# Asking for the zero points of a pair's down weights only when the next pair has landed

### What is the reference?

```python
def dequantize(imatrix, scales, zeros, group_size, out_dtype):
    rs = jnp.repeat(scales, group_size, axis=0)
    rz = jnp.repeat(zeros, group_size, axis=0)
    return ((imatrix.astype(rs.dtype) - rz.astype(rs.dtype)) * rs).astype(out_dtype)
...
x = _layernorm(x + attention(x, wq, wk, wv, wo))
gate_proj = dequantize(gate_w, gate_s, gate_z, 128, dt)    # 1024 x 3584
up_proj = dequantize(up_w, up_s, up_z, 128, dt)            # 1024 x 3584
down_proj = dequantize(down_w, down_s, down_z, 128, dt)    # 3584 x 1024
gate = jax.nn.silu(jnp.dot(x, gate_proj))
up = jnp.dot(x, up_proj)
x = _layernorm(x + jnp.dot(gate * up, down_proj))
```

### What was edited?

SyncE's `load_zeros(k)` gets one more wait: before it asks for rows k, the weights of pair k+1 must have landed. The last pair has no such wait. Everything else, the ring of four and the wait for a free entry among it, stays.

```diff
@@ -608,6 +608,8 @@
                 else:
                     sp.wait_ge(wo_lo_dve, len(WO_BY_DVE))
                     sp.wait_ge(wo_lo_pool, len(WO_BY_POOL))
+                if k + 1 < IT // 2:
+                    sp.wait_ge(slot_in[(k + 1) % PAIRS], 16 * ((k + 1) // PAIRS + 1))
                 rows = d["z_rows"][2 * k:2 * k + 2, :].rearrange("i n -> (i n)").unsqueeze(0).broadcast_to([P, 2 * HID])
                 sp.dma_start(z_rows[k % Z_RING], rows).then_inc(z_in[k % Z_RING], 16)
```

### Where does the old version spend its time?

The page is one execution under the profiler, slowest core; times in us unless marked ns, Lnnn a source line. Parts: engine busy times, 40 slices in busy tenths (PEclk is TensorE's granted clock), DMA queues, the critical chain, the costliest instruction groups (busy, mean ns, idle before and its releaser), DMA issues.

```text
span 319.4 us, 7194 instructions; the slowest of 8 cores (311.1 to 319.4 us)
## 1 busy us (share of the span) xinstructions
PE 291.2 (91%) x2704; PEld 225.1 (70%) x2704; DVE 253.9 (80%) x567; ACT 231.1 (72%) x519; POOL 163.6 (51%) x170
## 2 busy tenths in 40 slices
PE   7799798999979889999999999998999979999990
PEld 3467446777646554537988888887888858888880
DVE  2669969989998879857778877887797938888885
ACT  3656916465689982317799989897989849898992
POOL 4005765662477754028229685665475734657323
PEclk9999989999999999999999999999999979999997
DMA  7999622646745829899999999999999999200003
GB/s 189 309 323 304 197 51 66 148 103 189 233 108 129 128 99 174 154 191 180 207 190 183 209 178 200 198 176 207 176 195 188 204 193 213 84 2 0 2 3 131
DMA packets 18643, 51.21 MB, mean 160 GB/s; under 512 B 2264, under 2 KB 9336, under 8 KB 16760
## 3 DMA queue, kind: packets, MB, share of 16 engines
q0 software_dynamic: 2016, 22.02, 39.4%
q1 hardware_dynamic: 16160, 27.41, 31.6%
q10 hardware_dynamic: 432, 1.31, 1.3%
HBM read 69.98 MB, written 2.78 MB: 228 GB/s over the span
## 4 chain that ended last, share of the span: by engine, by line
PE 49%; DMA 27%; DVE 9%; POOL 5%; issue 4%; ACT 3%; SPq 2%; POOLq 0%; DVEq 0%
PE bank L1293 17%; PE bank L1008 11%; DMA x_space<-w 11%; DMA w_in<-z_rows 11%; PE bank L1308 8%; PE bank L1140 4%; DMA w_in<-w_first 3%; DVE w_space L1361 2%; PE bank L1091 2%; PE bank L1121 2%; POOL x_space L690 1%; SPq L563 1%; PE bank L1105 1%; DMA q_stack<-q_turned 1%; PE bank L1277 1%
## 5 line engine op out<-in xcount | busy, mean ns | idle before, releaser
L1571 DVE TENSOR_TENSOR bank<-bank,scales_in_sbuf 128x512 f32<-128x512 f32 x173 | 119.9, 698 | 30.6 <-PE bank L1293 24.5
L969 ACT ACTIVATE bank<-bank,scales_in_sbuf 128x256 f32<-128x256 f32 x318 | 129.2, 444 | 20.8 <-PE bank L1293 8.8
L1293 PE MATMUL bank<-q_stack,w_space 128*128 128x256 f16 x384 | 54.6, 276 | 0.3 <-DMA w_space<-w 0.2
L1008 PE MATMUL bank<-x_space,w_space 128*128 128x256 f16 (+1 forms) x240 | 39.1, 301 | 5.4 <-DVE w_space L1361 5.4
L1293 PEld LDWEIGHTS bank<-q_stack,w_space 128*128 128x128 f16 x384 | 37.5, 99 | 6.0 <-issue 0.4
L793 POOL CAST rope_stage<-k_stack 128x256 f16<-128x256 f32 x28 | 11.1, 396 | 58.8 <-PE bank L1308 43.0
L1293 PE MATMUL bank<-q_stack,x_space 128*128 128x256 f16 x256 | 37.1, 275 | 2.3 <-DMA x_space<-w 2.3
L1008 PEld LDWEIGHTS bank<-x_space,w_space 128*128 128x128 f16 x240 | 22.8, 99 | 18.5 <-issue 6.5
L917 ACT ACTIVATE x_space<-bank 128x512 f32<-128x512 f32 (+2 forms) x48 | 24.6, 524 | 13.6 <-PE bank L1124 8.4
L1293 PEld LDWEIGHTS bank<-q_stack,x_space 128*128 128x128 f16 x256 | 25.0, 98 | 5.9 <-issue 2.6
L690 POOL TENSOR_TENSOR w_space<-w_space,w_in 128x1024 f16<-128x1024 f16 x12 | 25.4, 2117 | 1.3 <-DMA w_in<-z_rows 1.3
(11 more groups left out here) (144 smaller groups left out, 557.4 us busy)
## 6 DMA issues: line engine op xcount, KB each, us to landing
w_space<-w POOLq DMA_DIRECT2D x6, 1536.0 KB, 34.1
w_in<-z_rows SPq DMA_DIRECT2D x14, 512.0 KB, 35.4
x_space<-w POOLq DMA_DIRECT2D x4, 1536.0 KB, 50.1
w_in<-woT SPq DMA_DIRECT2D x8, 512.0 KB, 7.0
slot_space<-w POOLq DMA_DIRECT2D x2, 1536.0 KB, 24.3
turn_space<-w POOLq DMA_DIRECT2D x2, 1536.0 KB, 30.6
x_space<-xT SPq DMA_DIRECT2D x8, 256.0 KB, 8.2
w_in<-w_late SPq DMA_DIRECT2D x8, 256.0 KB, 9.2
```

The lines of the kernel that those rows point to most:

```text
L969: last = nc.scalar.activation(part, part, ACT.Copy, scale=by[:, half:half + 1])
L1008: return nc.tensor.matmul(out, lhs(a, kt), rhs(c, kt), start=(begins and kt == 0 and n == 0), stop=(kt == KT - 1 and n == len(PARTS) - 1), ...
L1293: last = nc.tensor.matmul(halves[chain(i)][:, half, :], weights(i)[:, half * HID + g * P:half * HID + (g + 1) * P], x1s[a][:, g, :], start ...
L1571: nc.vector.tensor_tensor(halves[b], halves[b], over_tokens(by), ALU.mult).then_inc(dve_took, 1)
```

### How fast was the old version?

| what | before |
|---|---|
| time, median of 3 runs | 320.91 us (319.63 to 322.89) |
| profiled execution | 321.3 us, span of its slowest core 319.4 us (cores 311.1 to 319.4) |
| PE busy | 291.2 us (91%) |
| VectorE / ScalarE / GpSimd busy | 253.9 / 231.1 / 163.6 us |
| 140 to 300 us: PE busy, GpSimd busy | 155.0 us, 93.7 us of 160 |
| DMA busy share, 140 to 260 us | 0.99 to 1.02 in each stretch of 20 us |
| DMA busy share, 260 to 280, 280 to 300 us | 0.69, 0.01 |
| weights of a pair, issue to landing | 31.7 to 63.7 us for the pairs issued after 120 us (medians by slot 33.0 to 50.1) |
| zero rows of a pair, issue to landing | 18.8 / 35.4 / 50.8 us (min / median / max) |

### Did it help?

Change in run time: +3.6%.

The kernel became slower: 330.16 us in the median of 4 runs (329.01 to 332.83) against 321.22 us before on the same chip, ratio 1.0361 with a 95% interval of 1.0317 to 1.0406; the two medians alone give 1.028. Timed again on another chip it took 334.37 against 324.9 us, ratio 1.0282 (1.0238 to 1.0326). Kernels are compared through such ratios, because chips differ by a few us and a median can hold an execution in which part of the chip ran slow.

What follows compares the result with a forecast made beforehand. DMA engines were taken as full from 120 to 275 us, PE nearly full. Rows 10 us later slip halvings 8 to 9 us; 9 - 2 = 7 us, less 2.4 us, gives +4.5 to 5 us: 325.5 us, range 318 to 332.

Steps and rivals of the forecast that it cites:

- The path: Feed-forward part: late rows block GpSimd's clearing, the halving behind it slips 8 to 9 us, VectorE and PE stall.
- the lateness of the rows: Zero rows, asked for when pair k+1 has landed, come about 10 us later net, pairs landing about 4 us earlier.
- The turn: DMA queues alternate by packet while weights flow, so one pair and one set of rows need the same 11 us.
- the sum: Kernel time: 9 - 2 = 7 us slip by 250 us, 2.4 us comes back, net +4.5 to 5 us.
- The place: Hidden tile 10, begun 2.2 us after the halving of tile 8: that slack leaves 7 us slip by 250 us.
- The payback: PE's waits for weights: 2.4 us of the slip comes back, since pair 11 lands earlier than PE wants it.
- The way to the other side: Rows asked for alone land in 3 to 4 us, weight waits of 3.7 us go: 317.5 us; over 1% faster 0.13.

### Why was the prediction right in direction and too small?

**The main cause, shown.** The rows of zero points land about 16 us later than before in the first pairs, and GpSimd, which works in one fixed order, stands still on them with the halving of a hidden tile behind it. PE then waited 4.0 us for the halving of tile 0 (until 172.0 us) and 5.2 us for the hidden tile 6 (until 195.1 us), and ran at a lower clock after each. With the change kept and only GpSimd's clearing moved two tiles later, the kernel took 0.9985 of the time before, against 1.0361 and 1.0282 for the change alone on two chips. The control, the clearing moved without the change, took 0.996.

**The path was named rightly.** The forecast was: late rows, a blocked GpSimd, a late halving, VectorE waiting for the hidden buffer, PE with it. This is the chain in the trace.

**The step that failed: the lateness of the rows, 10 us forecast, 16 us measured.** The forecast said that rows asked for when pair k+1 lands take one turn of 11 us beside pair k+2. Rows 1 were asked for at 150.5 us and landed 18.1 us later; before, they had been in use from 153.0 us, now it was 168.7 us. Rows 3 took 18.2 us, and their clearing began at 191.3 us and not at 176.3 us. The median of all 14 sets is 16.6 us.

The turn itself was sized rightly; what the sum lacked is the time before the turn begins. Packets and MB of the changed kernel in three stretches, 138.7 to 143.9 us, 155.3 to 166.9 us and 200.3 to 206.6 us (q0 carries weights, q1 zero rows):

```profile
q0 software_dynamic: 59, 0.72, 85.7%
...
q0 software_dynamic: 143, 1.56, 82.1%
q1 hardware_dynamic: 145, 0.54, 18.0%
...
q0 software_dynamic: 64, 0.59, 61.5%
q1 hardware_dynamic: 144, 0.52, 41.3%
```

In the first stretch rows 0 had been asked for at 138.7 us, with no other set under way, and for 5.2 us not one packet of rows moved. Rows 1, asked for at 150.5 us, stood behind rows 0, which landed at 155.6 us. Then they had their turn, the second stretch: 145 packets of rows beside 143 of weights in 11.6 us, and they landed at 168.6 us. So some 5 us before the first packet, 11.6 us of turn and 1.7 us to the landing make the 18 us. The Trainium skill, "DMA: Bandwidth & Descriptors", section "Queues, rings and completion order", says that each DMA engine goes round-robin between the queues it has work for, a packet at a time; the equal counts of the second stretch agree.

**GpSimd had less in hand than the forecast gave it.** The forecast let rows land 1 to 3 us before their clear. In the kernel before, GpSimd already waited for rows four times, 5.4 us in all (its waits from 140 to 310 us: total us, times, longest):

```profile
POOL turn_space L690 <- DMA w_in<-z_rows: 2.1, 2, 1.7
POOL x_space L690 <- DMA w_in<-z_rows: 2.0, 1, 2.0
POOL w_space L690 <- DMA w_in<-z_rows: 1.3, 1, 1.3
```

**The place was wrong.** The sum took its slack from the hidden tile 10, which began 2.2 us after the halving it needs, and put the slip at about 250 us. The tightest places come first. In the timeline of the kernel before, PE's first down product began 0.4 us after the halving of tile 0 ended, and the hidden tile 6 began 0.2 us after the halving of tile 4 ended (182.45 us):

```profile
166.18 0.67 POOL L795 TENSOR_TENSOR rope_stage<-k_stack,rope_stage 128x256 f16<-128x256 f32 x1
...
167.24 0.60 PE L1308 MATMUL bank<-rope_stage,slot_space 128*128 128x256 f16 x4
...
176.31 2.12 POOL L690 TENSOR_TENSOR x_space<-x_space,w_in 128x1024 f16<-128x1024 f16 x1
181.30 0.40 POOL L793 CAST rope_stage<-k_stack 128x256 f16<-128x256 f32 x1 [2.88 <-PE bank L1308]
181.78 0.67 POOL L795 TENSOR_TENSOR rope_stage<-k_stack,rope_stage 128x256 f16<-128x256 f32 x1
...
182.69 0.41 DVE L1576 SCALAR_TENSOR_TENSOR k_stack<-bank,k_stack 128x256 f32<-128x256 f32 x1
```

Both lie where the halvings have not yet run ahead of the down products. The chain of the second stall closes by these rows: the clearing with rows 3 began 15.0 us late, 2.9 us of that went into idle time that GpSimd had before the halving of tile 4, and 0.2 us into the slack behind it; the hidden tile 6 began at 194.6 us, 12.0 us late. The loss was over by 200 us.

**The clock was left out.** 9.2 us of waiting went with 12.6 us of missing matmuls. From 168 to 172 us PE was idle. After this stall, and again after the second, the granted clock was about 0.6 of full speed, a mix of the levels of 2.4 and 1.2 GHz, and four matmuls took 1.03 us where they take 0.60 us (kernel after; stretch, its length, PE busy, granted clock, DMA share, GB/s):

```profile
172.00:176.00 4.00, 4.00 (x22) 0.58 1.01 209
...
196.00:200.00 4.00, 4.00 (x24) 0.60 1.05 186
```

These are some 3.4 us of slower matmuls, which no term of the sum held. Not all of them add to the time: the slow matmuls after the first stall only shorten the second wait, whose end is set by the landing of rows 3. From the hidden tile 6 to the hidden tile 10 the lateness grew from 12.0 to 13.4 us; an estimate of what the clock added is thus 1.4 us.

**The payback was partly right.** 2.4 us of waits for weights were to come back; on the slowest cores compared it was 5.1 us, a lower clock around 250 us among it. In sum: forecast 7 - 2.4 = 4.6 us, measured by matmuls 12.6 - 5.1 = 7.5 us, by the medians 8.9 us (the ratio of 1.0361 would be 11.6 us). The rest lies in part between cores: before the change only some had waits for weights to give back. In the profiled executions the mean span of the eight cores rose from 314.3 to 325.0 us, 10.7 us, while the slowest core rose by 8.2 us.

**The way to the other side did not come.** A set asked for alone was to land in 3 to 4 us even beside weights. That happened only behind the last pair (4.0 us); beside weights it took 10.7 to 19 us. The last set of the kernel before, from which the figure was taken, had itself needed 26.1 us from its request; the few us are only what passed after the set ahead of it had landed. And its 317.5 us counted on pairs that land 4 us sooner. They did land so: pair 5 at 184.4 us and not 188, pair 10 at 241.3 us and not 244.5. But with rows asked for one pair sooner than in the change, or with GpSimd unblocked, the ratios were 1.0013 and 0.9985. On the slowest cores of these two runs PE had no waits for weights left, but 6.2 and 5.9 us of waits for hidden tiles.

**Why some sets were fast.** Rows 5, 9 and 11 landed 10.7, 11.0 and 11.7 us after their request. The third stretch above is the transfer of rows 5: 144 packets of rows, but only 64 of weights. The weights had run short there, since pair 7 landed at 206.2 us and pair 8 had been asked for only at 203.8 us, so rows 5 did not have to share their whole turn.

**What stays open.** Why some 5 us pass between the request of a set and its first packet while weights are queued was not tried. The clock's share of the loss is an estimate; no run changed it alone.

### What carries over to other kernels?

When a transfer is held back to let another go first, its price is not bandwidth but its landing time, the wait before its first packet included, plus everything that stands behind its consumer in an in-order engine. So look for the consumer's tightest slack over the whole stage, first of all at the start, where no ring has run ahead yet. A small transfer asked for just in time into a saturated machine is not small: request it early, or put the instruction that waits for it behind the work that doesn't need it.

### What did the runs show that was not expected?

- A 512 KB set of rows, asked for with at most one other set under way, took 10.7 to 19 us beside the 1.5 MB weight loads, mostly longer than the 11.5 us from the landing of one pair of weights to that of the next. Its packets alternated with those of the weights for 11.6 us, but some 5 us passed before the first one. Behind the last pair the median was 4.5 us.
- Holding back rows 4 to 12 alone cost as much as holding back rows 0 to 12 (1.0275 and 1.0282 on the same chip): once one late set has delayed PE, the sets after it are on time again.
- Before the change the cores differed in how much they waited for weights. From 220 to 280 us four of them ran 552 matmuls, the slowest 501. From 160 to 200 us in the kernel after, all eight lost: 241 to 283 matmuls, where there had been 362 to 366.
